# Attention on one core: P.V for two units at a time, and V split inside the loop

**Profiler page.** One profiled execution on the slowest core, in us unless ns is written; L12 is line 12 of the kernel. 1 busy time (PEld: TensorE's weight loads), 2 busy tenths in 40 slices (PEclk: granted clock), 3 DMA queues, 4 the chain that ended last, 5 costly groups with the idle time before them and its releaser, 6 DMA issues.

```text
span 2796.9 us, 55183 instructions
## 1 busy us (share of the span) xinstructions
PE 2699.3 (97%) x16052; PEld 2118.1 (76%) x16052; DVE 1634.1 (58%) x2805; ACT 1617.1 (58%) x1984; POOL 1577.6 (56%) x1228
## 2 busy tenths in 40 slices
PE   7999999978999999999999999999999998799999
PEld 5878888855777777777777777777777776688887
DVE  7772223166777777777777777777777773322221
ACT  3331222165777777777777777777777784121221
POOL 2441000035788888888888888878888885630000
PEclk9999999988999999999999999999999998899999
DMA  3212000044333433433333333333333335510000
GB/s 132 57 57 64 15 15 15 1 169 161 86 87 90 96 86 89 96 86 90 96 87 91 95 87 91 94 88 91 93 89 92 92 91 184 168 36 15 15 15 16
DMA packets 128841, 224.97 MB, mean 80 GB/s; under 512 B 31121, under 2 KB 57745, under 8 KB 128146
## 3 DMA queue, kind: packets, MB, share of 16 engines
q1 hardware_dynamic: 126674, 220.07, 29.9%
q10 hardware_dynamic: 2112, 4.19, 0.4%
HBM read 103.55 MB, written 52.43 MB: 56 GB/s over the span
## 4 chain that ended last, share of the span: by engine, by line
PE 68%; DVE 4%; issue 3%; ACT 2%; DMA 2%; POOL 1%; DVEq 0%; SPq 0%; ACTq 0%; POOLq 0%
PE psum L55 13%; PE psum L56 13%; PE psum L57 13%; PE psum L1228 10%; PE psum L1288 7%; PE psum L1287 7%; PE psum L1267 4%; DVE MXS L1329 1%; PE psum L1245 1%; DVE X L1345 1%; ACT X L1314 1%; DMA XTL<-att_n 0%; DVE X L1347 0%; DMA exq<-X 0%; ACT VA L918 0%
## 5 line engine op out<-in xcount | busy, mean ns | idle before, releaser
L1174 POOL TENSOR_TENSOR PL<-PB,PH 128x1024 f16<-128x1024 f32 x512 | 1086.6, 2143 | 316.5 <-ACT PH L1305 312.8
L1329 DVE TENSOR_REDUCE MXS<-psum 128x2 f32<-128x512 f32 x1024 | 654.1, 678 | 2.5 <-PE psum L1228 2.4
L1305 ACT CAST PH<-PB 128x1024 f16<-128x1024 f32 x512 | 535.8, 1047 | 46.9 <-ACT PB L1302 5.2
L1302 ACT ACTIVATE PB<-psum 128x1024 f32<-128x1024 f32 x512 | 523.0, 1022 | 10.3 <-PE psum L1288 3.9
L1288 PE MATMUL psum<-X,K 128*128 128x512 f32 x1024 | 407.8, 398 | 0.0
L55 PE MATMUL psum<-XAH,WRH 128*128 128x512 f32 x1024 | 405.2, 396 | 2.6 <-DVE VREST L795 2.3
L1287 PE MATMUL psum<-X,K 89*128 89x512 f32 x1024 | 407.1, 398 | 0.1
L56 PE MATMUL psum<-XAH,WRL 128*128 128x512 f32 x1024 | 405.6, 396 | 0.0
L57 PE MATMUL psum<-XAL,WRH 128*128 128x512 f32 x1024 | 403.1, 394 | 0.0
L1228 PE MATMUL psum<-K,X 72*128 72x256 f32 x2048 | 382.6, 307 | 6.5 <-ACT X L1315 3.6
L1228 PEld LDWEIGHTS psum<-K,X 72*128 72x128 f32 x2048 | 277.6, 189 | 104.9 <-issue 47.0
(11 more groups left out here) (135 smaller groups left out, 4311.3 us busy)
## 6 DMA issues: line engine op xcount, KB each, us to landing
X<-X SPq DMA_DIRECT2D x256, 256.0 KB, 2.9
RAW<-in_ffw SPq DMA_DIRECT2D x44, 384.0 KB, 3.1
WRAW<-in_wrope SPq DMA_DIRECT2D x64, 256.0 KB, 3.1
att<-OSB SPq DMA_DIRECT2D x512, 32.0 KB, 1.6
b_xn<-att SPq DMA_DIRECT2D x32, 512.0 KB, 5.0
exq<-X SPq DMA_DIRECT2D x16, 512.0 KB, 4.2
exk<-X SPq DMA_DIRECT2D x16, 512.0 KB, 3.6
K<-exk SPq DMA_DIRECT2D x256, 32.0 KB
```

The costliest lines, as they stand in the source:

```text
L1174: nc.gpsimd.tensor_tensor(PL[:, k % 2, half_at], PB[:, b, :], PH[:, k % 2, half_at], ALU.subtract).then_inc(m["p_low"], 1)
L1302: nc.scalar.activation(PB[:, b, :], ST[b], ACT.Exp, scale=SC).then_inc(m["exps"], 1)
L1305: nc.scalar.copy(PH[:, slot, 1024 * b:1024 * (b + 1)], PB[:, b, :]).then_inc(m["p_high"], 1)
L1329: nc.vector.tensor_reduce(MXS[:, (k - 1) % 2, 2 * j:2 * j + 2], MX[j % 2].rearrange("p (q n) -> p q n", q=2), AXX, ALU.max).then_inc(m["ma ...
```

**Starting point.**

| | before |
|---|---|
| time, median of 3 (lowest to highest) | 2799.32 us (2795.42 to 2800.71) |
| profiled execution: own time, span | 2798.68 us, 2796.9 us |
| mean granted TensorE clock (share of full speed) | 0.984 |
| busy of the span: TensorE, VectorE, ScalarE, GpSimd | 2699.3, 1634.1, 1617.1, 1577.6 us |
| busy in a stretch of 500 us inside the loop (1200 to 1700 us): TensorE, weight load, VectorE, ScalarE, GpSimd | 497.15, 382.61, 360.97, 398.26, 405.50 us |
| TensorE busy in 560 to 700 us (projection) | 108.66 of 140 us |
| reciprocal of a turn (VectorE, 128x256), mean | 1738 ns |

**Computes.**

```python
def _L1_attn_ref(x, Wq_down, Wq_up, Wq_rope, Wkv_down, Wk_up, Wv_up, Wk_rope, Wo):
    c_q, c_kv = x @ Wq_down, x @ Wkv_down                  # latent 64
    q_c = (c_q @ Wq_up).reshape(b, s, 128, 4)
    q_r = (x @ Wq_rope).reshape(b, s, 128, 64)
    k_c = (c_kv @ Wk_up).reshape(b, s, 128, 4)
    v_c = (c_kv @ Wv_up).reshape(b, s, 128, 4)
    k_r = x @ Wk_rope                                      # one for all heads
    scores = (einsum('bqhd,bkhd->bhqk', q_c, k_c) + einsum('bqhd,bkd->bhqk', q_r, k_r)) / sqrt(68)
    out = einsum('bhqk,bkhd->bqhd', softmax(scores), v_c)
    return out.reshape(b, s, 512) @ Wo
...
x = x + 0.5 * ffn0(ln(x)); x = x + linear(ln(x)); x = x + 0.5 * ffn0(ln(x))
x = x + 0.5 * swiglu(ln(x)); x = x + attn(ln(x)); x = x + 0.5 * swiglu(ln(x))
```

**Change tried.**

- P.V is made in every second step, for two units: 32 matmuls that accumulate in the same 128x256 of PSUM. The weights of the even unit fill the even columns of each 32, those of the odd unit the odd ones, with zeros between. PH and PL get four slots instead of two.
- VectorE's copy of the sums to OSB is made once for two units, and the store follows it.
- V stays in fp32 in VA. GpSimd makes its three bf16 terms in the loop, for two units at a time, in four operations that wait for each other (`split_values`). The three-way split in the projection (VREST, `values_rest`, `values_low`) goes.
- The transposition of the maxima moves from the head of a step to behind P.V, and its result from the bank of P.V to the first bank of the scores. The wait for the negated maxima moves from P.V to the scores.
- The reciprocal of a turn's row sums is made in four quarters, at steps 7, 0, 0 and 1.

```diff
@@ -129,10 +128,11 @@
...
         PB = sbuf(set_b, "PB", [P, 2, 1024], F32)
-        PH = sbuf(set_b, "PH", [P, 2, 4 * 512], F16)
-        PL = sbuf(set_b, "PL", [P, 2, 4 * 512], F16)
+        PH = sbuf(set_b, "PH", [P, G, 4 * 512], F16)
         X1 = sbuf(set_b, "X1", [P, G, 2, GW], F32R)
-        OSB = sbuf(set_b, "OSB", [P, G, S], F32)
+        OSB = sbuf(set_b, "OSB", [P, 2, S], F32)
+        VR = sbuf(set_b, "VR", [P, 2 * GT, 2, HD], F32)
+        sbuf(set_b, "b_gap", [P, 448], F32)
         XAH = sbuf(set_b, "XAH", [P, DC, TOK], F32R)
...
@@ -142,16 +142,15 @@
...
         WRAW = sbuf(set_b, "WRAW", [P, 2, DC * P], F32)
-        VST = sbuf(set_b, "VST", [P, NT, 2, 32], BF16)
-        VA = sbuf(set_b, "VA", [P, NT, H * HD, NV], BF16)
+        VST = sbuf(set_b, "VST", [P, 2, 2 * (64 * GT + 1)], BF16)
+        VA = sbuf(set_b, "VA", [P, NT, H * HD], F32)
+        PL = sbuf(set_b, "PL", [P, G, 4 * 512], F16)
         MXS = sbuf(set_b, "MXS", [P, 2, 8], F32)
...
         early = ExitStack()
-        sbuf(early, "e_skip", [P, PL_AT], F32)
-        VREST = sbuf(early, "VREST", [P, 4, D], F32)
-        sbuf(early, "e_skip2", [P, RAW_AT - PL_AT - 4 * D], F32)
+        sbuf(early, "e_skip", [P, RAW_AT], F32)
         b_wd = sbuf(early, "b_wd", [P, DC * 2 * P], F32)
...
@@ -727,24 +726,24 @@
...
             pool.wait_ge(m["ones"], 1)
-            nc.gpsimd.memset(VST[:, :, :, :], 0.0).then_inc(m["vst_init"], 1)
+            nc.gpsimd.memset(VST[:, :, :], 0.0).then_inc(m["vst_init"], 1)
             pool.wait_ge(m["vst_init"], 1)
-            nc.gpsimd.memset(VST[:, :, :, 0:OR], 1.0).then_inc(m["vst_init"], 1)
+            for a in range(2):
+                for b in range(2):
+                    ones = values(a)[:, b, :, :, :, NV]
+                    nc.gpsimd.memset(ones, 1.0).then_inc(m["vst_init"], 1)
             for g in range(2, G):
                 inverse_root(pool, sb, g)
-                values_low(pool, g - 2)
-            for g in range(G - 2, G):
-                values_low(pool, g)
-
-        def values_low(pool, g):
-            for n in range(GT * g, GT * (g + 1)):
-                rest = VREST[:, n % 4, :]
-                pool.wait_ge(sp1["v_rest"], n + 1)
-                nc.gpsimd.tensor_scalar(VA[:, n, :, 1], rest, 1.0, 1.0, ALU.mult,
-                                        ALU.mult).then_inc(sp1["v_mid"], 1)
-                pool.wait_ge(sp1["v_mid"], n + 1)
-                nc.gpsimd.tensor_tensor(VA[:, n, :, 2], rest, VA[:, n, :, 1],
-                                        ALU.subtract).then_inc(sp1["v_low"], 1)
+
+        def values(a):
+
+            return VST[:, a, :].rearrange("p (g n) -> p g n", g=2)[:, :, 0:64 * GT].rearrange(
+                "p g (t h d e u) -> p g t h d e u", t=GT, h=2, d=HD, e=NTERM)[:, :, :, :, :, :, 0]
+
+        def value_tile(t, n, h):
+
+            at = 64 * GT * (t % 2) + 64 * n + 32 * h
+            return VST[:, t // 2, at:at + 32]
...
@@ -786,14 +785,6 @@
...
                                         ALU.subtract).then_inc(sp1["k_low"], 1)
-
-            def values_rest(g, t):
-                n = GT * g + t
-                dve.wait_ge(sp1["v_high"], n + 1)
-                if n >= 4:
-                    dve.wait_ge(sp1["v_low"], n - 3)
-                nc.vector.tensor_tensor(VREST[:, t, :], ex_bank(NEX + t), VA[:, n, :, 0],
-                                        ALU.subtract).then_inc(sp1["v_rest"], 1)
...
@@ -915,7 +904,7 @@
...
                     act.wait_ge(sp1["ex_ps"], NOUT * g + NEX + t + 1)
-                    nc.scalar.copy(VA[:, GT * g + t, :, 0], ex_bank(NEX + t)).then_inc(sp1["v_high"], 1)
+                    nc.scalar.copy(VA[:, GT * g + t, :], ex_bank(NEX + t)).then_inc(sp1["v_out"], 1)
                 if g + 1 < G:
...
@@ -947,7 +936,7 @@
...
                 elif g > 0:
-                    pe.wait_ge(sp1["v_rest"], GT * (g - 1) + n + 1)
+                    pe.wait_ge(sp1["v_out"], GT * (g - 1) + n + 1)
                 both = b_ckv if part else b_cq
...
@@ -1000,7 +989,7 @@
...
         AUX = bank(7)
-        PVO, TR = AUX[:, 0:S], AUX[0:8, S:S + P]
+        PVO, TR = AUX[:, 0:S], ST[0][0:8, 0:P]
...
@@ -1038,9 +1027,11 @@
...
-        def invert_terms(dve, i):
-            dve.wait_ge(o["terms_in"], i * 16)
-            nc.vector.reciprocal(terms[:, NV, :], terms[:, NV, :]).then_inc(o["recip"], 1)
+        def invert_terms(dve, i, n):
+            if n == 0:
+                dve.wait_ge(o["terms_in"], i * 16)
+            part = terms[:, NV, TS // 4 * n:TS // 4 * (n + 1)]
+            nc.vector.reciprocal(part, part).then_inc(o["recip"], 1)
...
@@ -1147,40 +1142,59 @@
...
                     load_ot(sp, g, 0, AHEAD, ot_in[g])
-            if k == 3 and from_turn(i, 2):
+            if k == 4 and from_turn(i, 2):
                 store_settled(sp, i)
...
             if active(i, k, 6) and k % 2 == 1:
-                wait_unit(sp, m["pv_out"], i, k, 6, 1, 1)
+                sp.wait_ge(m["pv_out"], pairs_of(i, k - 6))
                 p6, t6 = (i * 2 + (k - 6) // G), (k - 6) % G - 1
...
                     parts = att[2 * t6 + b:2 * t6 + b + 3:2, bass.ds(p6 * 2 + h, 1)].rearrange("g a d e n -> (a d e) g n")
-                    sp.dma_start(parts, OSB[32 * j:32 * j + OR, t6:t6 + 2, :]).then_inc(sums_out[t6 // 2], 16)
+                    sp.dma_start(parts, OSB[32 * j:32 * (j + 1), t6 // 2, :]).then_inc(sums_out[t6 // 2], 16)
         def pool_step(pool, i, k):
-            if active(i, k, 2):
-                t2, pair = (k - 2) % G, i * 2 + (k - 2) // G
-                wait_unit(pool, m["pv"], i, k, 6, 1, 1)
-                nc.gpsimd.tensor_copy(
-                    VST[:, GT * t2:GT * (t2 + 1), :, 0:OR].rearrange("p t h (d e) -> p t h d e", e=NTERM)[:, :, :, :, 0:NV],
-                    VA[:, GT * t2:GT * (t2 + 1), bass.ds(pair * 8, 8), :].rearrange("p t (h d) e -> p t h d e", h=2)
-                ).then_inc(m["vst"], 1)
+            if active(i, k, 2) and k % 2 == 1:
+                split_values(pool, i, k)
             if active(i, k, 4):
...
                     half_at = slice(1024 * b, 1024 * (b + 1))
-                    nc.gpsimd.tensor_tensor(PL[:, k % 2, half_at], PB[:, b, :], PH[:, k % 2, half_at],
+                    nc.gpsimd.tensor_tensor(PL[:, k % G, half_at], PB[:, b, :], PH[:, k % G, half_at],
                                             ALU.subtract).then_inc(m["p_low"], 1)
             if active(i, k, 0) and k % G == 0 and more_pairs(i, k):
                 split_rope(pool, i, k, (k // G + 1) % 2, i * 2 + (k // G + 1))
-            if k == 1 and from_turn(i, 2):
+            if k == 2 and from_turn(i, 2):
                 divide_terms(pool, i)
-            if k == 2 and from_turn(i, 2):
+            if k == 3 and from_turn(i, 2):
                 low_terms(pool, i)
             if k == 7 and from_turn(i, 1):
                 add_terms(pool, i)
+
+        def split_values(pool, i, k):
+            a, pair = (k - 3) % G // 2, i * 2 + (k - 3) // G
+            raw = VA[:, 2 * GT * a:2 * GT * (a + 1), bass.ds(pair * 8, 8)].rearrange(
+                "p (g t) (h d) -> p g t h d", g=2, h=2)
+            rest = VR[:, :, :, :].rearrange("p (g t) h d -> p g t h d", g=2)
+            done = i * (TURN // 2 * 4) + 2 * (k - 3)
+
+            def term(e):
+                return values(a)[:, :, :, :, :, e]
+
+            if active(i, k, 7):
+                pool.wait_ge(m["pv"], pairs_of(i, k - 7))
+                pool.sem_inc(m["waited"], 1)
+            nc.gpsimd.tensor_copy(term(0), raw).then_inc(m["vst"], 1)
+            pool.wait_ge(m["vst"], done + 1)
+            pool.sem_inc(m["waited"], 1)
+            nc.gpsimd.tensor_tensor(rest, raw, term(0), ALU.subtract).then_inc(m["vst"], 1)
+            pool.wait_ge(m["vst"], done + 2)
+            pool.sem_inc(m["waited"], 1)
+            nc.gpsimd.tensor_copy(term(1), rest).then_inc(m["vst"], 1)
+            pool.wait_ge(m["vst"], done + 3)
+            pool.sem_inc(m["waited"], 1)
+            nc.gpsimd.tensor_tensor(term(2), rest, term(1), ALU.subtract).then_inc(m["vst"], 1)
...
@@ -1239,10 +1253,6 @@
...
-            if active(i, k, 2):
-                wait_unit(pe, m["maxed"], i, k, 2, 4, 4)
-                wait_unit(pe, m["pv_out"], i, k, 6, 1, 1)
-                nc.tensor.transpose(TR, MXS[:, k % 2, :], ident[:, :]).then_inc(m["max_t"], 1)
             if active(i, k, 1):
...
@@ -1253,21 +1263,26 @@
...
                 queries((0, 1))
-            if active(i, k, 5):
-                t5 = (k - 5) % G
+            if active(i, k, 5) and k % 2 == 0:
                 wait_unit(pe, m["p_low"], i, k, 5, 2, 2)
-                wait_unit(pe, m["vst"], i, k, 5, 1, 1)
-                wait_unit(pe, m["pv_out"], i, k, 6, 1, 1)
-                wait_unit(pe, m["neg_max"], i, k, 2, 1, 1)
-                for kt in range(2):
-                    for half_p in (PH, PL):
-                        for j in range(4):
-                            h, b = j // 2, j % 2
```

(74 more changed lines are left out.)

**Effect.** New time over old: 0.9835, so faster.

| | before | after |
|---|---|---|
| time, median (lowest to highest) | 2799.68 us (2795.42 to 2800.71) | 2752.74 us (2749.07 to 2756.52) |
| span of the profiled execution | 2796.9 us | 2750.7 us |

The ratio is 0.9835, with a 95% interval of 0.9818 to 0.9852: 47 us faster, 1.65%. The prediction was 34 us faster, with a range of 9 to 51 us.

The account below looks back on a forecast made before the run. TensorE was taken to bound the attention loop. Savings of 24 (paired P.V), 9 (reciprocal) and 3 us (projection) sum to 36, from 2799 to 2763 us; 2766 was forecast, allowing for odd-step waits, range 2748 to 2790 us.

Parts of the forecast that it names:

- TensorE bounds the loop, and pairing saves a switch into and out of the narrow tiles: Attention loop: TensorE busy 497 of 500 us; paying the 32-column tile switch once per two units saves 0.19 us a pair, 24 us.
- The place of the transposition is worth nothing: Attention loop, TensorE: the transposition is made as often as before, so nothing was counted for its new place.
- The reciprocal costs the 8.9 us in which P.V waits for the negated maxima: Attention loop, once a turn: maxima stand behind a 1.74 us reciprocal; removing 32 waits of P.V gains 8.9 us, counted as 9.
- The projection gains the 4 us of waits for VREST, counted as 3: Projection: the waits for VREST, some 4 us, go with the three-way split; 3 us counted.
- GpSimd has room for the split: Attention loop: four operations take about 1.7 us a pair instead of 0.53; GpSimd's 11.7 us stay under TensorE's 12.7.
- An odd step may wait here and there for the queries' low halves: Attention loop: odd steps, 0.6 us shorter, may wait for low halves; the forecast was therefore 2766 instead of 2763 us.

**Why the time fell by 47 us, and which steps of the prediction held.**

The main cause is two changes beside the paired P.V. With V in fp32 and its split moved into the loop, alone, the kernel took 2782.3 us beside 2800.1, 18 us less; with the reciprocal in four quarters alone it took 2774.0 us, 26 us less. The paired P.V and the moved transposition together shorten the steps by another 43 us before any wait (12.92 to 12.58 us a pair of steps), but the kernel gives 31 of them back in a new wait. The start of the loop and the stretch behind it differ by 5 to 7 us between kernels that do the same work there, so the sum of the parts is not exact.

**TensorE bounds the loop, and pairing saves a switch into and out of the narrow tiles: held, with a size too small.** The prediction counted 0.09 us going in and 0.10 coming out, 0.19 a pair and 24 us in all. With P.V in every step again and everything else as after, the kernel was 10.6 us slower, a pair 12.74 us instead of 12.52 to 12.61. With P.V paired and the transposition at the head of the step, as before, the pair falls from 12.92 to 12.60 us, by 0.32: the switch also slows what follows it. Four maxima matmuls directly behind full 128-column ones reach the next query matmul 0.47 us after their first, behind a P.V or a transposition 0.56 to 0.58. An odd step without P.V has this 0.09 back as well. The Trainium skill, page TensorEngine Tiling (Array Packing), Key Properties, says that changing the tiling mode drains TensorE; the trace agrees as far as there is a gap on both sides of P.V (0.33 us going in where 0.23 is usual, 0.22 coming out where 0.11 is), at the change between 128-column work and four 32-column tiles. That it is the draining, and not something else at the same place, no run isolates.

**The place of the transposition is worth nothing: held with P.V paired, not otherwise.** Between full matmuls the transposition and the slower maxima behind it cost 0.12 us (0.82 us from the last scores matmul to the first query matmul with it, 0.70 without), behind P.V 0.02. With P.V in every step the moved transposition alone brings the pair from 12.92 to 12.74 us, more than half of the 0.34 us that both changes bring; with P.V paired it brings it from 12.60 to 12.58. So the two gains overlap and do not add up. In the time, the kernel with P.V paired and the transposition at the head again had the same loop, 1634.4 against 1634.0 us, and a time 6 us lower, 2746.3 us; those 6 us lie outside the loop, and their cause is open.

**The reciprocal costs the 8.9 us in which P.V waits for the negated maxima: the mis-sized term.** It cost 21 us in the loop: one step in eight was 0.69 us longer than the other 6.46 us, in 30 turns, and with the quarters alone it was 6.46 us and the loop 23 us shorter. The row of waits named the first wait only, 0.3 us at P.V. The reductions stand behind the negation on VectorE, so the second pair of maxima was late too, and that delay stands inside a group of matmuls, where no wait is reported.

**The projection gains the 4 us of waits for VREST, counted as 3: the other mis-sized term.** The first scores matmul came 16 us sooner with V alone, and 14 us sooner after. A stage in which TensorE is busy 109 of 140 us is paced by the other engines. VectorE lost sixteen subtractions of 0.69 us, and ScalarE's sixteen copies, 1.07 us each into bf16 columns that lie apart, became 0.60 us into contiguous fp32; the waits that this shortened carried other names than VREST. The thirty-two operations that GpSimd lost show in no wait. TensorE's granted clock in this stage, 0.84 from 560 to 680 us before, was 0.89 from 560 to 664 us with V alone, so a part of the gain may be the clock's. How the 14 to 16 us divide among these was not tried; some 2 us of them stand already at the projection's first operation on GpSimd in the profiled executions.

**GpSimd has room for the split: held.** It took 2.3 us a pair, not 1.7, and GpSimd stands at 460 of 500 us; it is named in only three waits of P.V, 5.2 us in all. With the new wait below taken away it is named nine times, and one even step in four grows to 7.02 us: there is little room left.

**"An odd step may wait here and there for the queries' low halves", 3 us: this step failed.** Another wait came, of another engine, ten times as large. Once a turn the first maxima wait for the load of the queries' rows: that step takes 7.93 us where 6.86 is usual, 1.07 us in each of 29 turns, 31 us in all. The chain of waits goes back through SyncE's queue. Here it is after, from the stores of a pair's sums to the late matmul (start us, us; SPq is the queue's issuing):

```profile
1501.29 0.63 SPq L1155
...
1508.90 0.65 SPq L1020
1509.67 0.52 SPq L1108
...
1512.52 0.26 SPq L1130
1512.89 3.03 DMA X<-exq
1516.04 0.73 PE psum L1242 x4
```

Every link up to 1512.8 us is the issue of a DMA, with nothing waited for. The stores of a pair send 32 partitions of 1 KB instead of 16 partitions of twice 1 KB, the same 32 KB each, and the four take 2.92 us to issue, with their gaps, instead of 1.92. With steps also shorter, the queue's own waits fell from 218 to 50 us, and it has no slack where a turn's load of the sums (0.65 us of issue) comes on top. With one short load a unit taken out of the queue (eight rows of K, which the scores then lack; some 0.3 us of issue each), nothing else changed, the wait was gone and the time 2727.6 us, 25 us less. With the load of a turn's sums cut from 512 to 128 KB, three of its four terms left out, and its issue kept at 0.65 us, the wait stayed for the most part, 19.0 of 24.7 us, and the loop took 7 us less. So the queue's issuing is the cause of most of it, and the bytes or the slower landing of that load the cause of a smaller part. The Trainium skill, page Perfetto Trace Analysis, section What "DMA-bound" means, lists an issuing sequencer whose track is solid with DMA slices as one of the ways to be bound by DMA; the trace agrees, with the DMA engines themselves busy 39% of the time in this stage.

The forecast of 34 us thus came near the 47 by errors that partly cancel: 12 us too little for the reciprocal, 11 too little for the projection, some 19 too little for the steps (43 against 24), and against them 31 us of a wait for which it allowed 3. That the number came near is in part luck.

**What to carry to other kernels.**

Size a delay by the period of the steps it disturbs, not by the row of waits: compare the long step with its neighbours, since a late engine delays several things and only the first is named. When steps get shorter, add up the issue times of the queue that feeds them, as for any engine; a layout that changes how many partitions a store spans changes them too. And in a stage where the bounding engine is not busy, count the work taken from the others, not only the waits that name it.

**What the runs showed of the hardware.**

- The issue time of these stores does not follow their bytes: on SyncE's queue one took 0.32 us (median) for 16 partitions of two rows of 1 KB, 0.58 us for 32 partitions of one, and 0.68 us for 16 partitions of one row, half the bytes, with some 0.2 us between one and the next each time. Which property of the shape sets it is open.
- A DMA issued from ScalarE's queue held ScalarE up until it was out: the four stores took 2.99 us to issue, ScalarE stood idle for 2.34 us from the end of its cast until behind the last of them, and the kernel took 3022.4 us instead of 2752.7.
- A matmul of 128 columns stationary behind a transposition or a P.V in 32-column tiles was slower than behind full 128-column ones: 0.56 to 0.58 against 0.47 us from the first of four, with 256 columns to stream, to the next query matmul.
